# Moving part of the last routed expert's filler matmuls behind it, in an attention and mixture-of-experts layer

**Trace summary.** The page is one execution under the profiler, slowest core; times in us unless marked ns, Lnnn a source line. Parts: engine busy times, 40 slices in busy tenths (PEclk is TensorE's granted clock), DMA queues, the critical chain, the costliest instruction groups (busy, mean ns, idle before and its releaser), DMA issues.

```text
span 2532.9 us, 36480 instructions; the slowest of 8 cores (2507.0 to 2532.9 us)
## 1 busy us (share of the span) xinstructions
PE 2159.5 (85%) x13327; PEld 1195.6 (47%) x13327; DVE 834.6 (33%) x1484; ACT 583.1 (23%) x898; POOL 382.7 (15%) x583
## 2 busy tenths in 40 slices
PE   5899999999999779888887897979998898586995
PEld 3555646556566434333443544545455444242431
DVE  0244444444444443473111111114011104345356
ACT  0033433434334455301010111111111111010115
POOL 1001101011010000110022222221222121201110
PEclk9999999999999889898998999999999899797998
DMA  9499999999999999996999999999999999888995
GB/s 161 77 117 123 121 116 123 121 122 119 118 121 116 181 136 177 159 118 137 193 180 210 229 220 236 234 238 224 228 238 233 239 220 231 240 195 203 181 239 215
DMA packets 119581, 448.70 MB, mean 177 GB/s; under 512 B 16692, under 2 KB 17204, under 8 KB 113744
## 3 DMA queue, kind: packets, MB, share of 16 engines
q0 software_dynamic: 80208, 300.15, 77.2%
q1 hardware_dynamic: 39168, 145.71, 17.4%
HBM read 653.61 MB, written 145.23 MB: 315 GB/s over the span
## 4 chain that ended last, share of the span: by engine, by line
PE 53%; DMA 29%; issue 6%; ACT 5%; DVE 5%; POOL 1%; DVEq 0%; ACTq 0%; POOLq 0%; SPq 0%
DMA ar<-w2x 10%; PE PP L1348 9%; PE PP L346 7%; PE PP L365 7%; DMA ar<-y_scr 6%; DMA ar<-w1x 5%; PE PP L1312 4%; PE PP L330 4%; ACT ar L505 4%; PE PP L922 3%; PE PP L746 3%; PE PP L494 3%; PE PP L944 3%; PE PP L519 3%; PE PP L458 2%
## 5 line engine op out<-in xcount | busy, mean ns | idle before, releaser
L1312 PE MATMUL PP<-ar 128*128 128x256 bf16 (+1 forms) x2816 | 389.2, 299 | 96.8 <-DMA ar<-w1x 69.0
L1312 PEld LDWEIGHTS PP<-ar 128*128 128x128 bf16 x2816 | 283.6, 103 | 207.1 <-issue 122.4
L1348 PE MATMUL PP<-ar 128*128 128x512 bf16 x1408 | 366.3, 396 | 16.3 <-DMA ar<-w2x 14.9
L505 ACT COPY ar<-PP 128x1024 bf16<-128x1024 bf16 (+1 forms) x192 | 153.6, 800 | 441.8 <-PE PP L494 441.8
L1228 DVE COPY ar<-PP 128x960 bf16<-128x960 bf16 x96 | 56.0, 599 | 580.3 <-PE PP L1219 580.3
L346 PE MATMUL PP<-ar 128*128 128x512 bf16 x1024 | 241.3, 379 | 1.3 <-DMA ar<-wqkv 1.2
L365 PE MATMUL PP<-ar 128*128 128x256 bf16 x2048 | 241.5, 273 | 0.0
L944 PE MATMUL PP<-ar 128*128 128x512 bf16 x704 | 197.1, 396 | 50.1 <-DVE ar L960 45.5
L960 DVE SCALAR_TENSOR_TENSOR ar<-PP,ar 128x512 f32<-128x512 f32 x256 | 167.5, 688 | 214.2 <-PE PP L944 213.1
L1348 PEld LDWEIGHTS PP<-ar 128*128 128x128 bf16 x1408 | 130.3, 101 | 210.0 <-issue 85.7
L464 DVE TENSOR_REDUCE st_sb<-PP 128x1 f32<-128x256 f32 (+7 forms) x128 | 173.7, 1357 | 129.2 <-PE PP L458 124.6
(11 more groups left out here) (137 smaller groups left out, 1847.8 us busy)
## 6 DMA issues: line engine op xcount, KB each, us to landing
ar<-wpre SPq DMA_DIRECT2D x173, 512.0 KB
ar<-w2x POOLq DMA_DIRECT2D x118, 512.0 KB
ar<-w1x POOLq DMA_DIRECT2D x105, 512.0 KB
wpre<-w1x POOLq DMA_DIRECT2D x93, 512.0 KB, 24.8
wpre<-w2x POOLq DMA_DIRECT2D x80, 512.0 KB, 24.6
ar<-y_scr SPq DMA_DIRECT2D x64, 512.0 KB
ar<-wqkv POOLq DMA_DIRECT2D x24, 1024.0 KB
ar<-xT POOLq DMA_DIRECT2D x8, 1024.0 KB
```

Of the source, the lines that this page charges most:

```text
L505: lambda e: e.copy(dst, tb[:, 0:nbl * 128].rearrange("p (kb n) -> p kb n", n=128)), "ac", 1)
L1312: m = sb.either("tensor", j, *[[(lambda e, dc=dc, w=w, bank=bank, cols=cols: e.matmul(psum_bank(bank)[:, 0:cols], w[:, dc * 128:(dc + 1) * ...
L1348: m = sb.mm((lambda e, fc=fc, w=w, po=po, t=t, dn=dn, end=end: e.matmul(psum_bank(2 * t + dn), Hr(fc)[:, t * 128:(t + 1) * 128], w[:, po * ...
```

**Starting point.**

| | us |
|---|---|
| median of 3 runs | 2554.1 |
| lowest and highest of them | 2546.87 and 2713.41 |
| profiled execution, its own time | 2534.47 |
| span of that execution (slowest core, 2) | 2532.9 |
| PE, DVE, ACT, POOL busy in it | 2159.5, 834.6, 583.1, 382.7 |
| share of the chain of waits: PE, DMA, issue, ACT, DVE | 53%, 29%, 6%, 5%, 5% |

**Computes.**

```python
x = layernorm(x + attention(x, Wq, Wk, Wv, Wo))          # 4 x 2048 x 2048, causal, 16 heads
flat = x.reshape(-1, 2048)
h = relu(einsum('td,ndf->ntf', flat, shared_w1) + shared_b1)      # 2 shared experts, width 1408
out = flat + einsum('ntf,nfd->td', h, shared_w2) + shared_b2.sum(0)
scores = sigmoid(flat @ centroids.T) + bias               # 16 routed experts, top 4
gating = top4(scores) / sum(top4(scores))
for j in range(16):
    yj = relu(flat @ routed_w1[j] + routed_b1[j]) @ routed_w2[j] + routed_b2[j]
    out += yj * gating[:, j]
x = layernorm(x + out)
```

**Modification.** Expert 15 gets 96 in place of 160 filler matmuls between its steps, so that the generator still has some when the expert is done. They are spent behind it, after the k=3 row loads have been placed in SyncE's order (before, these loads were placed 16 matmuls into group 7). Ahead of group 7's first PSUM addition on VectorE stand six row additions in place of ten; the others come in `close_tile`, two to a row tile.

```diff
-FILL_AT = {0: 72, 3: 64, 7: 64, 11: 32, 12: 32, 13: 128, 14: 160, 15: 160}
+FILL_AT = {0: 72, 3: 64, 7: 64, 11: 32, 12: 32, 13: 128, 14: 160, 15: 96}
...
             while todo or pend:
                 if not combine_load():
                     combine_add()
-            if j == NR - 1:
-                spend(100000)
-
 
         todo.extend((3, ti, hf) for ti in range(8) for hf in range(2))
         ybufs += [(NSLOT + 2 + i, xg_free[0]) for i in range(3)] + [(NSLOT + 5 + i, xgT_free[0]) for i in range(2)]
         ybufs += [(NSLOT + 7 + i, y_freed[0][0]) for i in range(3)]
+        while combine_load():
+            pass
         for b in range(5):
             give_bank(b, l2_free[b][0])
+        spend(100000)
...
         for _ in dense_group(GROUPS[-1], bias2=True, after_tile=close_tile):
             count += 1
-            if count == 16:
-                while combine_load():
-                    pass
             if count == 126:
-                for _ in range(10):
+                for _ in range(6):
                     combine_add()
                     combine_load()
```

**Forecast.** The prediction took full DMA engines to bound expert 15, and VectorE and row loads the stretch behind it. An expert 11 us shorter, less 2.6 us behind it, gave 8 to 9 us less: likeliest 2545 us, range 2530 to 2560.

**After the run.** Slower: a run takes 0.84% more time than it did.

The kernel became slower: its time stands to that of before as 1.0084, 95% interval 1.0057 to 1.0111, which is about 21 us of 2548. The medians, 2581.31 us (13 runs) against 2548.17 us (13 runs), lie further apart, because in 6 of the 13 new runs one die or both had a lower clock, and the ratio leaves such runs out on either side. The profiled execution took 2560.84 us, that of before 2534.47 us.

A forecast was written before the change was run, and what follows sets the result against it.

The forecast's parts named there:

- the price and the place of the moved matmuls: Behind expert 15: 62 matmuls at 0.217 us each, 13.5 us taken out of the expert and put there.
- VectorE's gap: Behind expert 15: VectorE and the row loads were said to have a gap where the moved 13.5 us would fit.
- The expert's end: Expert 15 was to end 11 us sooner, at most 13.5 us, its weights coming through full DMA engines.
- The stall ahead of group 7's first PSUM addition: PE's 7.03 us wait was to go: PE arrives 42.6 us after the expert, the six additions end at 39.5 us.
- The cost of six in place of ten additions: In the tail: four more row additions, two more row tiles at 6.76 us in place of 4.46, +4.6 us.
- The way to a loss: In expert 15: weights alone set its end, PE waits for them, 2.6 us stay as loss, 2557 us; no separate chance.
- PE hardly waits in expert 15: Inside expert 15: PE busy for all of a 10 us window, one wait for a weight unit of 1.40 us.
- the forecast gain: Whole kernel: 8 to 9 us less, from 11 us at the expert's end less 2.6 us behind it.

**Why the prediction was wrong.**

The main cause, shown: the fillers were moved to a place where VectorE, which has to empty their PSUM tiles, is held up by row additions that wait for their loads. (Emptying a tile is called its eviction.) From the end of expert 15 to the first matmul of group 7, the last shared group, the moved matmuls took 39.0 us (mean of the eight cores) in place of the 13.5 us that were reckoned. With only the order on VectorE turned behind the expert, so that the row additions still open there come behind the moved matmuls' PSUM additions, they took 25.9 us. With all row additions of rank 2 (the third of the four choices, added during expert 15) put behind them they took 17.3 us, and the kernel's time was that of before (ratio 0.9984, interval 0.9958 to 1.001, against 1.0084 for the change as it is). With those additions put off, the kernel without the move took the same time within the noise (0.9978, interval 0.9952 to 1.0004).

- **The step that failed** is the price and the place of the moved matmuls: 62 of them at 0.217 us each, 13.5 us, put where VectorE and the row loads were said to have their gap. The price per matmul was that of group 7's w1 matmuls, whose PSUM tiles ScalarE empties once in 16 matmuls. The moved ones are w2 matmuls: VectorE empties a tile after every two. And VectorE's gap was no free time. It was the wait of an engine that goes in program order: in the kernel before four row additions stood in it on core 2, waiting up to 6.22 us each for loads, and in the changed kernel the moved fillers' PSUM additions stand behind such waits. The free banks were full after five matmuls. The term was 39.0 in place of 13.5 us, 25.5 us too little, which is more than the whole loss of 19.4 us in the trace. (The trace has 63 moved matmuls and not 62, which is 0.2 us.)
- **Of the 25.5 us**, on core 2, 9.21 and 10.57 us are PE's two waits. Another 2.2 us is the clock: the ten matmuls between the waits took 4.42 us, 0.44 each in place of 0.217, in windows with a granted clock of 0.50, the lower of TensorE's two levels (1.2 GHz), behind 9.21 us in which PE did nothing. The rest is VectorE's own pace: it empties a tile in 0.60 us (19.22 us for 32), PE fills one in 2 x 0.217 = 0.43. So even with VectorE free of such waits the fillers take 17.3 us and not 13.5.
- **The expert's end** was to come 11 us sooner, and came 10.0 us sooner. The size was right and the reason only half: not the weights held it (its waits for `w2x` in the changed kernel were at most 2.7 us on any core, and a wait of 12 to 14 us at its start is in both kernels), but again a row addition ahead of the eviction between the two passes of the expert's w2 matmuls, where PE's wait grew from about 3 us to between 10 and 13. With those additions put off the expert was 19.4 us shorter than before. Less work of PE stood between the row loads, and the loads did not come sooner by as much. That the size came out so near was in part luck.
- **The stall ahead of group 7's first PSUM addition** was to go, and went: the addition came 1.8 us after the w1 matmuls in place of 18.5. But the six row additions ahead of it were over only 50.9 us after the expert's end on core 2 (2475.0), not 39.5, so the delay of 39.0 us ahead of group 7 has its part in that. With the rank-2 additions put off, the addition still came 12.7 us after the w1 matmuls with the move and 15.2 without it.
- **The cost of six in place of ten additions**, +4.6 us in the tail, was right: with ten kept in the changed kernel the way from the expert's end was 4.7 us shorter. Six in the old place, with nothing moved, made no difference (ratio 1.0013, interval 0.9991 to 1.0036).
- **The way to a loss** that was named, weights that hold the expert's end, was the wrong one. Among the moved matmuls of the changed kernel PE waited for weights on one core only, 0.82 us.

The prediction began with the reading that PE hardly waits in expert 15. That holds for the 10 us window it was taken from and not for the expert. The trace before shows the pattern of the loss at the end of expert 14, as expert 15 begins. Core 2, PE and VectorE:

```profile
2320.13 1.52 PE L944 MATMUL PP<-ar 128*128 128x512 bf16 x5
...
2324.14 1.29 DVE L1279 SCALAR_TENSOR_TENSOR ar<-ar,gk_sb 128x1024 f32<-128x1024 f32 x1 [0.99 <-DMA ar<-y_scr]
2327.24 1.28 DVE L1279 SCALAR_TENSOR_TENSOR ar<-ar,gk_sb 128x1024 f32<-128x1024 f32 x1 [1.81 <-DMA ar<-y_scr]
2332.14 1.28 DVE L1279 SCALAR_TENSOR_TENSOR ar<-ar,gk_sb 128x1024 f32<-128x1024 f32 x1 [3.62 <-DMA ar<-y_scr]
2333.34 1.88 DVE L960 SCALAR_TENSOR_TENSOR ar<-PP,ar 128x512 f32<-128x512 f32 x3
2334.18 0.59 PE L944 MATMUL PP<-ar 128*128 128x512 bf16 x1 [12.52 <-DVE ar L960]
```

Five fillers (L944), then a wait of 12.52 us for a PSUM addition (L960) that stands behind three row additions (L1279) waiting for loads. On one core of this execution, and on five in the changed kernel's, the profile puts the wait at this place down to the weight load `w1x`, so it isn't shown that VectorE alone held PE here; that fillers placed behind an expert would stand behind row additions could be read from it all the same.

The Trainium skill, page "PSUM — Partial Sum Buffer", section "Engine vs sequencer instructions", states that VectorE's queue is strictly first in, first out. The trace agrees: the eviction at 2433.60 started as the row addition at 2432.40 was done, 9.5 us after PE's last matmul of the expert had ended at 2424.1.

**What to carry to other kernels.**

Before moving matmuls into a quiet stretch, ask which engine empties their PSUM tiles, how often, and what stands ahead of that engine in program order there: an engine that idles because its next instruction waits for a load is not free. Price a matmul by a row of the same kind in the same place, with its eviction: here the same matmuls are 13.5 us by another row's price, and they took 17.3 us at the pace of their evictions and 39.0 us behind the waits for loads. Where a chain of loads sets the pace, work taken out from beside it can come back as a wait: here the chain's end came 6.7 us sooner for 13.5 us taken out.

**What the runs showed that was not expected.**

What the move costs depends on where the row additions stand: with them in their old order the change as made costs 0.84%, and with them put off the move makes no difference that could be measured (0.9984 with it, 0.9978 without). Nor did it bring the forecast gain there: with the additions put off the expert was 14.8 us shorter with the move, and the way behind it 15.1 us longer. Putting sixteen row additions off to the end of the stage (on core 4 seven of them came in a row in 8.45 us, the others with waits for loads of at most 2.8 us between them) cost nothing that could be measured, though VectorE then does all of them right ahead of the tail.
